# Moving the neighbour weights of three graph layers from before the gathers to after the sums

**Trace summary.** The page is one execution under the profiler, slowest core; times in us unless marked ns, Lnnn a source line. Parts: engine busy times, 40 slices in busy tenths (PEclk is TensorE's granted clock), DMA queues, the critical chain, the costliest instruction groups (busy, mean ns, idle before and its releaser), DMA issues. The chain is left out here.

```text
span 9028.1 us, 122770 instructions
## 1 busy us (share of the span) xinstructions
PE 5697.3 (63%) x21099; PEld 4139.9 (46%) x21100; DVE 5025.8 (56%) x10261; ACT 2174.0 (24%) x5885; POOL 5355.8 (59%) x5953
## 2 busy tenths in 40 slices
PE   6666657656666665565555655552556599976565
PEld 4444435444454444454444544442444444444444
DVE  7656657777888555544455455546444433334445
ACT  2555543323333300011000200001000044433333
POOL 0577750037776577766777577774777700037776
PEclk9988889988877888888888888886777799987767
DMA  2222236653333333333333333333333343433333
GB/s 60 90 106 106 106 131 188 194 168 105 105 105 95 119 105 105 105 99 105 105 105 105 99 105 105 105 105 110 105 105 105 103 139 135 136 119 105 105 105 116
DMA packets 569595, 1019.45 MB, mean 113 GB/s; under 512 B 106357, under 2 KB 393772, under 8 KB 569508
## 3 DMA queue, kind: packets, MB, share of 16 engines
q0 software_dynamic: 263648, 723.34, 26.5%
q1 hardware_dynamic: 294676, 288.31, 9.8%
q10 hardware_dynamic: 11184, 6.83, 0.3%
HBM read 757.50 MB, written 260.58 MB: 113 GB/s over the span
## 5 line engine op out<-in xcount | busy, mean ns | idle before, releaser
L1485 PE MATMUL ps_sum<-ring,onehot 128*128 x11648 | 3759.9, 491 | 2750.4 <-SPq L420 1422.1
L1485 PEld LDWEIGHTS ps_sum<-ring,onehot 128*128 128x128 f32 x11648 | 2858.7, 253 | 3621.2 <-issue 3072.6
L852 POOL DMA_INDIRECT ring<-table,stage x3920 | 3707.9, 946 | 1267.0 <-issue 1153.4
L1186 DVE TENSOR_TENSOR acc<-acc,ps_sum 128x256 f32 x4992 | 2097.6, 420 | 2626.5 <-PE ps_sum L1485 2024.5
L824 POOL DMA_INDIRECT by_src<-ring,stage x784 | 760.7, 970 | 349.1 <-issue 237.5
L852 POOL DMA_INDIRECT ring<-rel_table,stage x784 | 741.0, 945 | 280.0 <-issue 274.8
L635 ACT COPY stage<-D_idx 128x8 int32 (+1 forms) x294 | 57.2, 197 | 2827.3 <-PE ps_sum L1485 2825.7
L1390 PE MATMUL ps_sum<-ring,nhT 128*128 128x512 f32 x1568 | 711.5, 597 | 0.6
L867 POOL COPY acc<-zeros 128x256 f32 (+1 forms) x245 | 103.7, 424 | 1004.2 <-ACT nodes L746 706.9
L1437 PE MATMUL ps_sum<-acc,keep 128*128 x1664 | 502.6, 456 | 283.1 <-DVE keep L1102 282.1
L1092 DVE TENSOR_TENSOR onehot<-ps_M,D_key 128x1024 f32<-128x1024 f32 x520 | 631.5, 1215 | 6.0 <-issue 5.4
(11 more groups left out here) (183 smaller groups left out, 3839.4 us busy)
## 6 DMA issues: line engine op xcount, KB each, us to landing
ring<-by_src SPq DMA_DIRECT2D x98, 1056.0 KB, 5.3
rel_table<-onehot SPq DMA_DIRECT2D x392, 256.0 KB, 2.1
ring<-table,stage POOLq DMA_INDIRECT x3920
table<-nt SPq DMA_DIRECT2D x196, 128.0 KB, 1.7
by_src<-ring,stage POOLq DMA_INDIRECT x784, 2.4
ring<-rel_table,stage POOLq DMA_INDIRECT x784
acc<-in_x_dram SPq DMA_DIRECT2D x12, 896.0 KB
hD<-nodes SPq DMA_DIRECT2D x49, 128.0 KB, 1.7
```

Source lines behind the costliest of these rows:

```text
L852: nc.gpsimd.indirect_dma_start(out=ring[:, slot, 0:D], out_offset=None, in_=table, in_offset=bass.IndirectOffsetOnAxis(ap=stage[:, slot:sl ...
L1186: nc.vector.tensor_tensor(a, a, ps_sum[:, j:j + 1, :], ALU.add).then_inc(added, 1)
L1485: ins = nc.tensor.matmul(ps_sum[:, j:j + 1, :], onehot[:, GROUP * (k % 2) + j, :], ring[:, ds(slot, 1), 0:D], start=True, stop=True)
```

**Old kernel.**

| what | value |
|---|---|
| median time | 9030.26 us |
| the profiled execution: its time, its span | 9029.91 us, 9028.1 us |
| TensorE matmuls busy | 5697.3 us (63%) |
| VectorE busy | 5025.8 us (56%) |
| ScalarE busy | 2174.0 us (24%) |
| GpSimd busy | 5355.8 us (59%) |
| gathers of pass 1 to 5 (L852, 3920) | 946 ns each, first 1925.0 us, last 7216.3 us |
| mean granted TensorE clock | 0.827 |

**Computes.**

```python
h = jnp.maximum(_layernorm(x), 0.0)
x = x + _L0_gnn_ref(h, ...)                 # two hops of a weighted sum over edges, relu: x is then x1
h = jnp.maximum(_layernorm(x), 0.0)
# _L1_gnn_ref: three layers, h starts as above
for l in range(3):
    agg = segment_sum(h[src], dst) * inv_deg          # mean over the neighbours
    h = h @ W_self[l] + agg @ W_neigh[l] + bias[l]
    if l < 2:
        h = relu(h)
x = x + h
h = jnp.maximum(_layernorm(x), 0.0)
x = x + _L2_gnn_ref(h, ...)                 # normalised convolution
h = jnp.maximum(_layernorm(x), 0.0)
x = x + _L3_gnn_ref(h, ...)                 # 16 relations
```

**Patch.** The tables of layers 2 to 4 now hold h itself. The sums over the neighbours (`acc`) are transposed and multiplied by W_neigh in the node stage after the pass, and the product is scaled with `inv_deg` and added to `keep` from PSUM. The hop stage and the end of the block make their relu from `keep` or `acc` with a scale and a bias per row in one ScalarE operation (`shift`, `weigh`), and the tables are stored out of `keep`. The own product in the pass first copies the tile and transposes it; in pass 4 x1 is loaded and added to it there (`mix`). TensorE walks its node stages unrolled.

```diff
+def walk_unrolled(eng, steps, do):
+
+    for it in range(-LEAD, TILES + 2):
+        steps.iteration(eng, do, it, it // 2, it % 2)
...
         HOP = NodeStage("hop",
-                      [("rstd", 1), ("stats", 2), ("norm", 1), ("moments", 2), ("resid", 3)],
-                      [("hT", 0), ("keep", 0), ("table", -2), ("relu", 1), ("std", 2)],
-                      [("prod", -1), ("hT", 1)], [("clear", 3)])
-
-        SAGE_V = [("sum", 3)]
-        SAGE_S = [("hT", 0), ("keep", 0), ("table", -2), ("relu", 2)]
-        SAGE1 = NodeStage("sage1", SAGE_V, SAGE_S, [("prod", -1), ("hT", 1)], [("clear", 3)])
-        SAGE2 = NodeStage("sage2", SAGE_V, SAGE_S, [("prod", -1), ("hT", 1)], [("clear", 3)])
+                      [("rstd", 1), ("stats", 2), ("shift", 1), ("moments", 2), ("resid", 3)],
+                      [("relu", 1), ("std", 2)], None, [("clear", 3)])
+
+        SAGE_V = [("sum", 1)]
+        SAGE_S = [("aT", 2), ("relu", 0)]
+        SAGE_T = [("turn", 2), ("prod", 1)]
+        SAGE1 = NodeStage("sage1", SAGE_V, SAGE_S, SAGE_T, [("clear", 2)])
+        SAGE2 = NodeStage("sage2", SAGE_V, SAGE_S, SAGE_T, [("clear", 2)])
 
         SAGE3 = NodeStage("sage3",
-                       [("rstd", 1), ("stats", 2), ("sum", 3), ("moments", 2), ("norm", 1), ("resid", 3)],
-                       [("std", 2), ("scaled", 1)], None, [("clear", 3)])
+                       [("rstd", -1), ("stats", 0), ("weigh", -1), ("moments", 0), ("shift", -1), ("sum", 1)],
+                       [("aT", 3), ("scaled", -1), ("std", 0)], [("turn", 3), ("prod", 2)], [("clear", 3)])
...
-            def __init__(self, name):
-                self.v = Steps(sem(name + "_vector"), [("fetch", 0), ("self", -1)], 0)
-                self.t = Steps(sem(name + "_tensor"), [("prod", 0)], 0)
-        own_products = {l: OwnProducts(f"own{l}") for l in (2, 3, 4)}
+            def __init__(self, name, l):
+                self.last = "mix" if l == 4 else "self"
+                self.v = Steps(sem(name + "_vector"), [("copy", 1), ("fetch", 0), ("self", -1)] + (
+                    [("mix", -1)] if l == 4 else []), 1)
+                self.t = Steps(sem(name + "_tensor"), [("prod", 0), ("turn", 1)], 1)
+        own_products = {l: OwnProducts(f"own{l}", l) for l in (2, 3, 4)}
...
-            def relay(l):
+            def relay(l, load=None):
 
                 def groups(i, ks):
                     for k in ks:
+                        if load and k % 2 == 0 and not (isinstance(i, int) and 2 * i + k // 2 >= TILES):
+                            load(2 * i + k // 2, i, k // 2)
                         sp.wait_ge(gathered[k], 16 * GROUP * ((l - 1) * groups_of[k] + i + 1))
                         sp.sem_inc(arrived, 1)
                 whole = CHUNK_GROUPS // LAP
-                with sp.Fori(0, whole) as i:
+                groups(0, range(LAP))
+                with sp.Fori(1, whole) as i:
                     groups(i, range(LAP))
...
 
             def put_x(t, i, b):
                 sp.wait_ge(HOP.v.sem, HOP.v.at("resid", t))
-                sp.dma_start(node_rows(x1D, t), ny[b][:, :]).then_inc(x1_out[b], 16)
-
-            def put_table(t, i, b):
-                sp.wait_ge(HOP.s.sem, HOP.s.at("table", t))
-                sp.dma_start(node_rows(tables[2], t), nt[b][:, :]).then_inc(HOP.store[b], 16)
-            walk_sp([("x", 2), ("store", -2)], dict(x=put_x, store=put_table))
+                if not first(t):
+                    sp.wait_ge(x1_out[b], 16 * i)
+                sp.dma_start(node_rows(x1D, t), acc[:, ds(t, 1), :].rearrange("p o d -> p (o d)")).then_inc(x1_out[b], 16)
+
+            def put_kept(S, tab):
+                def do(t, i, b):
+                    sp.wait_ge(S.s.sem, S.s.at("relu", t))
+                    sp.dma_start(node_rows(tab, t), keep[:, ds(t, 1), :].rearrange("p o d -> p (o d)")
+                                 ).then_inc(S.store[b], 16)
+                return do
+            walk_sp([("x", 2), ("store", 0)], dict(x=put_x, store=put_kept(HOP, tables[2])))
...
-
-                def body(t, i, b):
-                    sp.wait_ge(S.s.sem, S.s.at("table", t))
-                    sp.dma_start(node_rows(tab, t), nt[b][:, :]).then_inc(S.store[b], 16)
-                over_tiles(sp, body)
-
-
-            relay(4)
+                over_tiles(sp, put_kept(S, tab))
+
+
             for b in range(2):
                 sp.wait_ge(x1_out[b], 16 * TABLE_TILES[b])
-            sp.wait_ge(SAGE2.v.sem, SAGE2.v.at("sum", TILES - 1))
 
             def load_x(t, i, b):
                 if not first(t):
-                    sp.wait_ge(SAGE3.v.sem, SAGE3.v.at("resid", t - 2))
+                    sp.wait_ge(own_products[4].v.sem, own_products[4].v.at("mix", t - 2))
                 sp.dma_start(nx[b][:, :], node_rows(x1D, t)).then_inc(SAGE3.load[b], 16)
+            relay(4, load_x)
 
             def put_table(t, i, b):
                 sp.wait_ge(SAGE3.s.sem, SAGE3.s.at("scaled", t))
                 sp.dma_start(node_rows(tables[5], t), nt[b][:, :]).then_inc(SAGE3.store[b], 16)
-            walk_sp([("load", 3), ("store", 0)], dict(load=load_x, store=put_table))
+            walk_sp([("store", -1)], dict(store=put_table))
...
+            def relu_shifted(S, source, to, done=None):
+                def do(t, i, b):
+                    act.wait_ge(S.v.sem, S.v.at("shift", t))
+                    if done and not first(t):
+                        act.wait_ge(done[b], 16 * i)
+                    nc.scalar.activation(to(t, b), source[:, ds(t, 1), :], ACT.Relu, bias=mv[:, b, 2:3],
+                                         scale=mv[:, b, 3:4]).then_inc(S.s.sem, 1)
+                return do
+
+            def turned_sums(S):
+                def do(t, i, b):
+                    act.wait_ge(S.t.sem, S.t.at("turn", t))
+                    if not first(t):
+                        act.wait_ge(S.t.sem, S.t.at("prod", t - 2))
+                    nc.scalar.copy(nhT[b][:, :, :], TT[b]).then_inc(S.s.sem, 1)
+                return do
+
+            def relu_kept(S):
+                def do(t, i, b):
+                    act.wait_ge(S.v.sem, S.v.at("sum", t))
+                    nc.scalar.activation(keep[:, ds(t, 1), :], wide(ny[b]), ACT.Relu).then_inc(S.s.sem, 1)
                 return do
...
-            walk(act, HOP.s, dict(hT=high(HOP), relu=relu(HOP, "norm", nh), keep=keep_turned(HOP),
-                                  table=table(HOP), std=std(HOP)))
+            walk(act, HOP.s, dict(relu=relu_shifted(HOP, acc, lambda t, b: keep[:, ds(t, 1), :]), std=std(HOP)))
             load_weights(2, L1_ws[1], L1_wn[1])
-            act.wait_ge(HOP.s.sem, HOP.s.at("keep", TILES - 1))
             stage_indices(D_idx, 2)
             for l, S in ((3, SAGE1), (4, SAGE2)):
+                walk(act, S.s, dict(aT=turned_sums(S), relu=relu_kept(S)))
+                act.wait_ge(S.t.sem, S.t.at("prod", TILES - 1))
                 if l == 3:
-                    act.wait_ge(own_products[2].t.sem, own_products[2].t.at("prod", TILES - 1))
                     load_weights(3, L1_ws[2], L1_wn[2])
                 else:
-                    act.wait_ge(own_products[3].t.sem, own_products[3].t.at("prod", TILES - 1))
                     load_weights(4, L2_w)
-                walk(act, S.s, dict(hT=high(S), relu=relu(S, "sum", ny), keep=keep_turned(S), table=table(S)))
-                act.wait_ge(S.s.sem, S.s.at("keep", TILES - 1))
                 stage_indices(D_idx, l)
 
 
-            def scaled(t, i, b):
-                act.wait_ge(SAGE3.v.sem, SAGE3.v.at("norm", t))
-                if not first(t):
-                    act.wait_ge(SAGE3.store[b], 16 * i)
-                nc.scalar.activation(nt[b][:, :], nh[b][:, :], ACT.Relu, scale=dinv[:, ds(t, 1)]).then_inc(SAGE3.s.sem, 1)
-            walk(act, SAGE3.s, dict(scaled=scaled, std=std(SAGE3)))
+            walk(act, SAGE3.s, dict(aT=turned_sums(SAGE3), std=std(SAGE3),
+                                    scaled=relu_shifted(SAGE3, keep, lambda t, b: wide(nt[b]), SAGE3.store)))
             stage_indices(S_idx, 5)
...
-            def clear(S, by, step):
+            def clear(S, by, step, read=None):
 
                 def do(t, i, b):
                     pool.wait_ge(by.sem, by.at(step, t))
+                    if read:
+                        pool.wait_ge(read[b], 16 * i + 16)
                     nc.gpsimd.tensor_copy(acc[:, ds(t, 1), :], wide(zeros)).then_inc(S.p.sem, 1)
                 walk(pool, S.p, dict(clear=do))
 
             gathers(tables[1], 1, [(hop_table_out, 16)])
-            clear(HOP, HOP.v, "resid")
+            clear(HOP, HOP.s, "relu", x1_out)
             gathers(tables[2], 2, stored(HOP))
-            clear(SAGE1, SAGE1.v, "sum")
+            clear(SAGE1, SAGE1.t, "turn")
             gathers(tables[3], 3, stored(SAGE1))
-            clear(SAGE2, SAGE2.v, "sum")
+            clear(SAGE2, SAGE2.t, "turn")
             gathers(tables[4], 4, stored(SAGE2))
```

(137 more changed lines are left out.)

**Forecast.** GpSimd's gathers were taken to pace the passes, unchanged, so the four stages between them decide: 20 (hop) + 8 (middle layers) + 8 (third layer) = 36 us, 9030 - 36 = 8994 us, range 8970 to 9018.

**After the run.** The kernel needs nearly the same time, 0.15% more.

The changed kernel takes 9042.87 us (median of 20 runs, 9040.23 to 9051.96) against 9030.18 us of the kernel before (20 runs, 9027.54 to 9033.61): 12.7 us more, a ratio of 1.0015 with a 95% interval of 1.0008 to 1.0021. It is a little slower, where 36 us less had been forecast.

The account below looks back on a forecast made before the run.

Parts of the forecast that it names:

- The added work in passes 2 to 4 fits into the gaps and costs nothing: Passes 2 to 4: extra copy, transposes and pass 4's addition, under 75 us of VectorE, fit beside GpSimd's gathers, costing nothing.
- The third layer's stage gets 8 us shorter at about 1.85 us a tile: Third layer's stage: normalising and residual additions go, but relu, square root and reciprocal follow in one turn; 8 us less.
- The strongest way to the other side: Three weighted layers: in-order steps lock into a longer loop, 0.5 us more a tile, 9085 us; slower had 0.05.
- The hop stage loses about 20 us: Hop stage: TensorE and three ScalarE copies leave the chain, some 2 us a tile becomes 1.55, about 20 us less.
- Each middle layer gains 4 us: Two middle layers: TensorE still paces them, one ScalarE copy leaves the chain at their ends; 4 us each, together 8.

Follow-up runs that it names:

- the one of 9040.42 us: Changed kernel with the third layer's square root placed ahead of the previous tile's scaled relu; its profiled execution took 9040.42 us, the median was 9018.56 us.
- the one beside which the kernel before took 9046.41 us: Changed kernel with both the third layer's square root ahead of the scaled relu and x1 loads before group 2t - 0.12t; 9012.40 us.

**Why the prediction was wrong.**

The main cause of the measured outcome: the change makes three of the four stages between the passes shorter, as was forecast, but VectorE stands still in pass 4 for rows of x1 that are loaded too late (25.9 us), and in the stage of the third layer a ring of steps between VectorE and ScalarE sets a slower pace (most of 16.5 us). Together that is 42.4 us of loss in the profiled executions against 26.4 us of gain; the medians differ by 12.7 us. With the loads placed earlier and the square root put ahead of the scaled relu, and nothing else changed but SyncE's loop, which was written out (9042.74 us with that alone), the kernel took 0.9962 of the time of the kernel before (0.9948 to 0.9976), which is 34 us less.

1. **"The added work in passes 2 to 4 fits into the gaps and costs nothing": wrong in pass 4, right in passes 2 and 3.** This is the step that failed first, and it was the largest: the term was put at nothing and measured 25.9 us (980.3 us before, 1006.2 after). The work does fit: passes 2 and 3 kept their length to 0.2 us, and with the same copies, transposes, additions and loads in pass 4, but no wait for the loaded rows (zeros were added in place of x1), the pass took 980.6 us. What was not weighed is that an engine that works in order can stand still for a row that arrives late.

   SyncE tied the load of tile t to gather group 2t of 98. VectorE works through the products in 104 groups, because a chunk of edges that belongs to two node tiles is multiplied twice, and it needs the row after its first 2t + 2 groups. That point is gather group 98/104 x (2t + 2), about 1.88t + 1.9, so the load at 2t falls behind by 0.12 groups with every tile. By this count the two meet at tile 16. At tile 25 the load is one gather group (10 us) late, and at tile 48 it is 3.7 groups late; the ring holds 4. The trace has the first wait at tile 25, 505 us into the pass, and a wait in each of the 24 tiles from there on, 161.4 us in all, the longest 12.3 us. That VectorE runs about a group behind the gathers would explain why tiles 17 to 24 don't wait; it was not measured. The ring takes up most of the waits: only in the last 140 us of the pass is it full and GpSimd stops, in seven holes of 1.9 to 5.9 us, 27.4 us together, where 0.3 us each is usual. That is the loss of the pass.

   With the loads at group 2t - 0.12t instead and all waits kept, no wait for them was left, pass 4 fell to 981.2 us, and the kernel took 9015.1 us where the same kernel with the loads at 2t took 9042.7.

2. **"The third layer's stage gets 8 us shorter at about 1.85 us a tile": wrong, it got 16.5 us longer.** The forecast saw that scaled relu, square root and reciprocal follow each other in one turn, but summed the ring too low. On one tile in the middle of the stage the trace has 0.51 us from the start of the scaled relu to that of the square root, 0.31 to the reciprocal, 1.12 to the shift and 0.39 to the next scaled relu: 2.33 us. The tiles alternate between this and 2.19 us, so the pace is 2.26. Before the change it was 2.00 us, and VectorE was busy for 88 of 97 us. So VectorE was relieved of 15 us of work and the stage still became longer. With the square root of the next tile placed ahead of the scaled relu, the pace fell to 1.81 us and the pause from 129.0 to 107.2 us, below the 112.5 us of the kernel before, with all of TensorE's new work in it.

   Of the 16.5 us, 11.6 lie in the pace and 4.8 in the time from the last gather to the first scaled relu. Of this start some 2.5 us belong to the late loads, for with these alone put right the pause fell from 129.0 to 126.5 us.

   The scaled relu itself was a part of what was mis-sized. It took 600 ns, where the kernel before had 508 ns with only a scale from a column and about 440 ns for a plain relu. The Trainium skill, "ScalarE: Activation LUTs", section "What ACT_TABLE_LOAD costs", puts an ACTIVATE at 186 ns + 0.833 ns an element and 93 ns more for each operand that is a column, which for 256 elements and two columns makes an estimated 585 ns. The trace's 600 lies 3% above that; for the plain relu the same rule makes an estimated 399 ns, and the trace has some 40 more.

3. **The strongest way to the other side named the right kind of mechanism.** It said that the in-order steps may lock into a longer loop, 0.5 us a tile in three layers. That happened in one of the three, and measured against the pace of before it was 0.26 us a tile. The late load, the larger half of the loss, was not among the ways.

4. **"The hop stage loses about 20 us": right in kind, too large.** The pause with the hop stage, the one before pass 2, went from 119.4 to 108.3 us, 11.1 less. The forecast went from some 2 us a tile to 1.55. The 104 us behind that 2 us ran 5.6 us into pass 2 and held more than the 49 tiles; from tile to tile the stage had taken 1.84 us, and it now took 1.71. It has the same kind of ring, relu ahead of the next square root: VectorE waited there 14.9 us for square roots (19.3 before). That this order costs the difference was not tried.

5. **"Each middle layer gains 4 us": too small for sage1, and right for sage2 only by its clock.** The pauses fell by 11.1 us (sage1, before pass 3) and 4.2 us (sage2, before pass 4). TensorE is full in both, 53 of 53 us and 55 of 55 us while the tiles are cleared, so it does pace them, at 1.1 us a tile. The granted clock goes with the difference between the two. While the tiles are cleared it was 1.00, the level of 2.4 GHz throughout, in sage1 after and 0.94 before, in sage2 0.95 after and 0.97 before. It does so in the other runs of the changed kernel too: with zeros added in place of x1, sage1 had 0.97 and a pause of 71.0 us, and sage2 had 1.00 and 68.7 us. Over all of them pauses of about 69 us go with 1.00, of 70 to 71 with 0.97, and of 72 to 73 with 0.95. So at 0.97 the pause of a middle layer fell from 77.1 us to about 71. In both stages the wait for the table's landing became 2.8 us shorter (8.3 to 5.5).

With both faults mended the gain of 34 us is near the 36 us forecast, but partly by luck. In that kernel's profile the pause with the hop stage is 109.3 us, 10 less than before where 20 had been forecast; those of the middle layers are 70.5 and 70.7, together 16 less where 8 had been; and that of the third layer's stage is 104.3 us, the 8 less that had been.

**What to carry to other kernels.**

When work moves into a loop that another engine paces, check not only that it fits but that what it needs is issued in step with the engine that consumes it: two counters that differ by 6% (98 and 104 groups here) drift apart by nearly the whole depth of the buffer before the end. In a stage of small steps on in-order engines, sum the ring of each pair of engines as well as each engine's work, and put the short step that the other engine waits for ahead of the long one that it doesn't wait for; here that swap was worth 22 us. An average that looks half idle (VectorE 522 of 1007 us) says nothing on whether a single late row stops it. And take the length of a stage from the events at its borders: a window that reaches 5.6 us into the next pass made the hop stage look as if it had more to give than it had.

**What the runs showed of the hardware.**

A relu on ScalarE over 128 x 256 float32 with both scale and bias from a column took 600 ns, against 508 ns with a scale from a column alone. Three operations on VectorE over a single column took 147, 159 and 164 ns (product, shift, reciprocal), a third of what an operation over 128 x 256 took there (482 ns), so replacing a full-width operation by a column operation saves less than its size suggests. Gathers kept to 946 ns each, at steps of 1.25 us, in five of the seven profiled executions, whatever VectorE and SyncE did beside them, as long as the ring had room. In the other two, the one of 9040.42 us and the one beside which the kernel before took 9046.41 us, they took 949 ns, and the passes were 2.0 to 3.4 us longer. With 3920 gathers in passes 1 to 5, 3 ns each are an estimated 12 us, the larger part of the 17.7 us by which the kernel before was slower there.
